# Loading and splitting the second image's patches in free memory, with finer load signals and a different engine for one weight split

### Which function is being tuned?

```python
# tokens: 196 patches of an image, each 768 values, then 77 rows of text behind them
h = concatenate([einsum('bsk,ek->bse', patches, w) + b, txt], axis=1)     # 273 x 512
# attention, one projection for queries and keys, 8 heads of 64
q, v = layernorm(h) @ W_qkv                # split by head
score = -(|q_t|^2 + |q_s|^2 - 2 q_t.q_s);  scale = 1 / (|q| * max|x| + eps)
h = h + softmax(100 * score * scale) @ v @ W_proj + b_proj
# feed-forward with weights merged for each image
x = layernorm(h)
g = mean(relu(x @ gfc1_w.T + gfc1_b) @ gfc2_w.T + gfc2_b)                  # 8 gates
W1m = W1 + sum_e g_e tv_W1[e];  W2m = W2 + sum_e g_e tv_W2[e]              # biases likewise
lng = ln_g + 0.03 * (tv_ln_g - ln_g).sum(0);  lnb likewise
out = layernorm(x + relu(x @ W1m.T + b1m) @ W2m.T + b2m) * lng + lnb;  return h + out
```

### What does the change do?

The second image's patches get staging of their own: raw in `rows[1]`, the parts in the memory of `wg`. Their load is issued right behind the token weights. GpSimd splits them, and also makes the low part of the query weights, which VectorE did. `tv_gain` and `tv_bias` are loaded from ScalarE's queue with a semaphore of their own, `tok_bias` has its own too, and `rows_ld` counts the four other row loads. TensorE begins with three matmuls of the identity and the two sums, and only then the tokens of image 0. ScalarE's copies of the projection and gate weights stand further back.

```diff
@@ buffers
+        second = wg[:].rearrange("p a b c -> p (a b c)")[:, 0:2 * KC * NPATCH]
+        second_parts = second.rearrange("p (r k n) -> p r k n", r=2, k=KC)
+        raw_second = rows[1][:].rearrange("p a b -> p (a b)")[:, 0:KC * NPATCH].rearrange("p (k n) -> p k n", k=KC)
-        ROWS = 16 * 7
+        ROWS = 16 * 4
+        PROJ_LOW, GATE_LOW = 3, 4
@@ SyncE
                     if n == GATE:
-                        sp.wait_ge(w_low, Q + 1)
+                        sp.wait_ge(q_low, 1)
                 load_weights(TOK1)
-                for dst, src in ((tv_gain, tv_ln_g), (tv_bias, tv_ln_b), (gate_bias[:], gfc1_b)):
-                    sp.dma_start(dst, src).then_inc(rows_ld, 16)
+                sp.dma_start(raw_second, x[1]).then_inc(second_ld, 16)
...
-                sp.dma_start(tok_bias[:], tok_b.partition_broadcast(P)).then_inc(rows_ld, 16)
+                sp.dma_start(tok_bias[:], tok_b.partition_broadcast(P)).then_inc(tok_bias_ld, 16)
                 load_weights(Q)
                 load_weights(V)
-                for dst, src in ((proj_bias, b_proj), (norm_gain, ln_g), (norm_bias, ln_b)):
+                for dst, src in ((norm_gain, ln_g), (norm_bias, ln_b), (proj_bias, b_proj)):
                     sp.dma_start(dst[:], src.partition_broadcast(P)).then_inc(rows_ld, 16)
-                load_patches(1)
+                sp.dma_start(gate_bias[:], gfc1_b).then_inc(rows_ld, 16)
                 load_weights(PROJ)
+                load_txt(1, 1)
                 load_weights(GATE)
-                load_txt(1, 1)
@@ GpSimd
+                pool.wait_ge(second_ld, 16)
+                nc.gpsimd.tensor_copy(second_parts[:, 0], raw_second).then_inc(second_high, 1)
+                pool.wait_ge(second_high, 1)
+                nc.gpsimd.tensor_tensor(second_parts[:, 1], raw_second, second_parts[:, 0].bitcast(F32),
+                                        ALU.subtract).then_inc(second_split, 1)
+
+                pool.wait_ge(w_high, Q + 1)
+                nc.gpsimd.tensor_tensor(wq[:, 1], raw_q, wq[:, 0].bitcast(F32), ALU.subtract).then_inc(q_low, 1)
                 pool.wait_ge(v_high, 1)
                 nc.gpsimd.tensor_tensor(wv[:, 1], raw_v, wv[:, 0].bitcast(F32), ALU.subtract).then_inc(v_low, 1)
@@ TensorE
-                        pe.wait_ge(patch_split, t + 2 if (i, p) == (0, 1) else 2 * i + p + 1 + (2 * i + p > 0))
+                        if (i, p) == (0, 1):
+                            pe.wait_ge(second_split, 1)
+                        else:
+                            pe.wait_ge(patch_split, max(2 * i + p, 1))
+                        parts = second_parts if (i, p) == (0, 1) else patches[:]
...
                 pe.wait_ge(id_ready, 3)
-                tokens(0, 0)
-
-                pe.wait_ge(rows_ld, ROWS)
+                for _ in range(EARLY):                     # EARLY = 3
+                    pe.matmul(ps[:, WARM_BANK, :], ident[:], ident[:].unsqueeze(1).to_broadcast([P, 4, P]), start=True, stop=True)
+                pe.wait_ge(tv_norms_ld, 32)
                 pe.matmul(ps[:, NORM_BANKS[0], :], ones[0:E, :], tv_gain, start=True, stop=True)
                 pe.matmul(ps[:, NORM_BANKS[1], :], ones[0:E, :], tv_bias, start=True, stop=True).then_inc(sums_mm, 1)
+                tokens(0, 0)
                 tokens(0, 1)
@@ ScalarE
+                for dst, src in ((tv_gain, tv_ln_g), (tv_bias, tv_ln_b)):
+                    nc.scalar.dma_start(dst, src).then_inc(tv_norms_ld, 16)
                 for n in (TOK0, TOK1, Q):
                     split_high(n)
                 act.wait_ge(w_ld[V], 16)
                 nc.scalar.copy(wv[:, 0], raw_v).then_inc(v_high, 1)
-                act.wait_ge(patch_ld, 32)
-                for t in range(2):
-
-                    act.wait_ge(tok_mm[0], t + 1)
-                    at, n = TILES[t]
-                    nc.scalar.copy(patches[:, 0, :, at:at + n], raw_patches[:, :, at:at + n]).then_inc(patch_high, 1)
                 root_of_variance(0, 0, var1, std1)
-                split_high(PROJ)
-                split_high(GATE)
                 act.wait_ge(xT_free[0], 1)
                 high_part(0, 0, x1T_mm, x1T_high, X1T_BANKS)
+                split_high(PROJ)
                 turned_queries(0, 0, range(HP2))
+
+                act.wait_ge(tok_mm[1], 2)
+                split_high(GATE)
@@ VectorE
-                for n in (TOK0, TOK1, Q):
+                for n in (TOK0, TOK1):
                     split_low(n)
-                for t in range(2):
-                    dve.wait_ge(patch_high, t + 2)
-                    at, n = TILES[t]
-                    dve.tensor_tensor(patches[:, 1, :, at:at + n], raw_patches[:, :, at:at + n],
-                                      patches[:, 0, :, at:at + n].bitcast(F32), ALU.subtract).then_inc(patch_split, 1)
...
-                dve.wait_ge(rows_ld, ROWS)
+                dve.wait_ge(tok_bias_ld, 16)
                 token_statistics(0, 0)
                 first_norm(0, 0)
+                dve.wait_ge(rows_ld, ROWS)
+                dve.wait_ge(second_split, 1)
                 merge_norms()
                 low_part(0, 0, x1T_high, x1T_low, X1T_BANKS)
```

More of the change, by code:

```diff
@@ L173, in prepare_and_attend @@
         rows_ld, gfc2_ld, id_ready, sums_mm, norms_dve = sem("rows_ld"), sem("gfc2_ld"), sem("id_ready"), sem("sums_mm"), sem("norms_dve")
-        ROWS = 16 * 7
+        tv_norms_ld, tok_bias_ld, q_low = sem("tv_norms_ld"), sem("tok_bias_ld"), sem("q_low")
+        second_ld, second_high, second_split = sem("second_ld"), sem("second_high"), sem("second_split")
+        ROWS = 16 * 4
+        PROJ_LOW, GATE_LOW = 3, 4
         patch_ld, patch_high, patch_split = sem("patch_ld"), sem("patch_high"), sem("patch_split")
@@ L203, in prepare_and_attend @@
         GATE_BANKS = [2, 3, 4, 5]
-        WARM_BANK = 0
+        WARM_BANK, EARLY = 0, 3
         PV_BANKS = [2, 3, 4]
@@ L233, in load_patches @@
                     if n:
-                        sp.wait_ge(patch_split, n + (n > 1))
+                        sp.wait_ge(patch_split, n - 1)
                     sp.dma_start(raw_patches[:], x[n]).then_inc(patch_ld, 16)
@@ L296, in split_patches @@
                 def split_patches(n):
-                    pool.wait_ge(patch_ld, 16 * n + 16)
-                    pool.wait_ge(tok_mm[(n - 1) % 2], 2 * ((n - 1) // 2) + 2)
+                    pool.wait_ge(patch_ld, 16 * n)
+                    pool.wait_ge(tok_mm[0], 2 * (n - 1))
                     nc.gpsimd.tensor_copy(patches[:, 0], raw_patches[:]).then_inc(patch_high, 1)
-                    pool.wait_ge(patch_high, n + 2)
+                    pool.wait_ge(patch_high, n)
                     nc.gpsimd.tensor_tensor(patches[:, 1], raw_patches[:], patches[:, 0].bitcast(F32),
@@ L336, in _ @@
                 begin(0, 0)
-                pool.wait_ge(w_low, GATE + 1)
+                pool.wait_ge(w_low, GATE_LOW)
                 nc.gpsimd.memset(v[1][:], 1.0).then_inc(init, 1)
@@ L389, in tokens @@
                                     pe.wait_ge(w_high if r == 0 else w_low, kc // KH + 1)
-                                m = pe.matmul(ps[0:n, tok_banks(i, p)[t], :], patches[:, xk, kc, at:at + n], tok_wT[:, wk, kc, :],
+                                m = pe.matmul(ps[0:n, tok_banks(i, p)[t], :], parts[:, xk, kc, at:at + n], tok_wT[:, wk, kc, :],
                                               start=(r + kc == 0), stop=(r == 2 and kc == KC - 1))
@@ L397, in queries @@
                     if i + p == 0:
-                        pe.wait_ge(w_low, Q + 1)
+                        pe.wait_ge(q_low, 1)
                     for k in range(HP2):
@@ L480, in project @@
                     if i + p == 0:
-                        pe.wait_ge(w_low, PROJ + 1)
+                        pe.wait_ge(w_low, PROJ_LOW)
                     banks, last = proj_banks(i, p), 2 * i + p + 1 == B
@@ L496, in gates @@
                     if i + p == 0:
-                        pe.wait_ge(w_low, GATE + 1)
+                        pe.wait_ge(w_low, GATE_LOW)
                     if j is not None:
```

### What does the profiler show before the change?

One profiled execution on the slowest core, in us unless ns is written; L12 is line 12 of the kernel. 1 busy time (PEld: TensorE's weight loads), 2 busy tenths in 40 slices (PEclk: granted clock), 3 DMA queues, 4 the chain that ended last, 5 costly groups with the idle time before them and its releaser, 6 DMA issues.

```text
span 734.1 us, 13110 instructions; the slowest of 8 cores (726.6 to 734.1 us)
## 1 busy us (share of the span) xinstructions
PE 677.1 (92%) x4736; PEld 620.3 (84%) x4736; DVE 503.9 (69%) x929; ACT 451.9 (62%) x1071; POOL 335.7 (46%) x261
## 2 busy tenths in 40 slices
PE   3788999999999997899999999999999999999980
PEld 2466877887887885799999999999999999999970
DVE  2477475468347536234778998889988899888767
ACT  2362760664286263213777878878788787887561
POOL 0321402212020200202867778787787877878315
PEclk9797999999999899655999999999999999999995
DMA  8900003100200250171856655766556665575103
GB/s 212 272 7 1 0 1 90 46 1 1 100 1 1 87 203 0 33 270 52 296 170 237 218 174 164 243 236 217 178 166 238 235 215 175 168 256 166 52 12 122
DMA packets 25218, 97.54 MB, mean 133 GB/s; under 512 B 3250, under 2 KB 3378, under 8 KB 21826
## 3 DMA queue, kind: packets, MB, share of 16 engines
q1 hardware_dynamic: 25154, 96.71, 40.3%
HBM read 89.98 MB, written 6.72 MB: 132 GB/s over the span
## 4 chain that ended last, share of the span: by engine, by line
PE 54%; DVE 2%; ACT 1%; issue 0%; DVEq 0%
PE ps L1119 25%; PE ps L1132 14%; PE ps L1153 13%; PE ps L1151 1%; PE ps L1177 1%; DVE out_stats L1463 0%; DVE tv_pool L1473 0%; DVE tv L1480 0%; PE ps L1169 0%; ACT sums L1247 0%; DVE products L1487 0%; ACT tv_pool L1235 0%; PE ps L1088 0%; DVE tv L1487 0%; DVE shifts L1458 0%
## 5 line engine op out<-in xcount | busy, mean ns | idle before, releaser
L1332 POOL TENSOR_TENSOR sums<-sums,products 128x512 f32<-128x512 f32 x210 | 273.8, 1330 | 114.1 <-ACT products L1276 102.3
L1119 PE MATMUL ps<-gates,tv 128*128 128x64 f32 x1536 | 192.0, 282 | 0.0
L1119 PEld LDWEIGHTS ps<-gates,tv 128*128 128x128 f32 x1536 | 190.8, 201 | 0.1
L1276 ACT ACTIVATE products<-tv_pool,pool_gates 128x256 f32<-128x256 f32 x420 | 187.4, 505 | 0.3 <-POOL sums L1332 0.3
L1206 ACT CAST w<-ps 128x512 fp32r<-128x512 f32 x98 | 57.5, 587 | 101.5 <-DVE ps L1393 99.4
L1153 PE MATMUL ps<-hid,w 128*128 128x274 f32 x768 | 112.7, 293 | 0.0
L1153 PEld LDWEIGHTS ps<-hid,w 128*128 128x128 f32 x768 | 102.2, 189 | 0.0
L1398 DVE TENSOR_TENSOR w<-ps,w 128x512 fp32r<-128x512 f32 x98 | 67.2, 686 | 23.7 <-ACT w L1206 22.8
L1416 DVE TENSOR_TENSOR acc<-ps,acc 128x546 f32<-128x546 f32 x120 | 83.3, 714 | 0.1
L1393 DVE TENSOR_TENSOR ps<-ps,base 128x512 f32<-128x512 f32 x98 | 67.5, 688 | 19.7 <-PE ps L1119 19.2
L320 POOL TENSOR_TENSOR h<-h,norm_bias 98x512 f32<-98x512 f32 (+1 forms) x12 | 15.0, 1276 | 140.2 <-DVE rows L735 140.2
(11 more groups left out here) (165 smaller groups left out, 931.3 us busy)
## 6 DMA issues: line engine op xcount, KB each, us to landing
tv<-tv_W SPq DMA_DIRECT2D x90, 512.0 KB, 5.7
tv_pool<-tv_W_pool SPq DMA_DIRECT2D x16, 1024.0 KB, 5.5
base<-shared_W SPq DMA_DIRECT2D x16, 512.0 KB, 5.0
raw_patches<-x SPq DMA_DIRECT2D x4, 588.0 KB, 6.0
x_scratch<-xT SPq DMA_DIRECT2D x2, 1096.0 KB, 6.1
x<-x_scratch SPq DMA_DIRECT2D x2, 1096.0 KB, 11.2
v<-w_qkv SPq DMA_DIRECT2D x2, 1024.0 KB, 15.1
tv<-tv_W SPq DMA_DIRECT2D x1, 2048.0 KB, 11.1
```

The costliest lines, as they stand in the source:

```text
L1119: m = pe.matmul(in_bank(c, k)[:, :, n * STRIPE:(n + 1) * STRIPE], lhs, gates[:], start=True, stop=True)
L1276: nc.scalar.activation(products[:, n // 2 % PRODUCTS, k], tv_pool[tc % 2][:, e], ACT.Copy, scale=pool_gates[:, 2 * pair + k, e:e + 1]).the ...
L1332: nc.gpsimd.tensor_tensor(total, total, products[:, m % PRODUCTS], ALU.add).then_inc(pooled, 1)
```

### How long did it take before?

| | |
|---|---|
| runs | 735.85, 737.21, 777.95 us |
| profiled execution, its own time | 735.88 us |
| its span on the slowest core (core 5) | 734.1 us |
| spans of the 8 cores | 726.6 to 734.1 us |
| mean granted clock, core 5 | 0.937 |
| busy share: TensorE, VectorE, ScalarE, GpSimd | 92%, 69%, 62%, 46% |

### Did it help?

The edit hardly moved the run time (-0.4%).

The change made the kernel 0.4% faster: 734.14 us (median of 20 executions, 731.92 to 810.41) against 736.88 us before (median of 20), ratio 0.996 with a 95% interval of 0.9951 to 0.9969. The profiled execution took 734.18 us; its slowest core, core 3, spans 732.4 us. The gain is 2.7 us, where 10 were forecast.

A forecast was written before the change was run, and what follows sets the result against it. It took TensorE, held by loads, as the bound where the change acts. Removing 8.0, about 3 and 2.5 us (13.5) and giving back about 3 starts the queries 10 us earlier: 727 us, between 721.5 and 732.5.

The forecast's parts named there:

- 10 were forecast: Start of image 0's queries: 10 us earlier than the 45.6 us before, reaching the end nearly whole.
- Loads held TensorE between the two images' tokens, and the change takes that away.: Between the two images' tokens: TensorE waits on row loads; the stretch from 24.5 to 32.5 us, 8.0 us, is removed.
- An earlier start of the queries reaches the end nearly whole.: After the queries start: the order of work is unchanged, so nearly all of the 10 us should reach the end.
- The token matmuls go at 0.23 us each, 3 us off for image 0 and 2.5 for image 1.: Token matmuls: 0.23 us each in place of 0.32 and 0.30, saving about 3 and 2.5 us over 33 and 36.
- Three us are given back, and the queries start near 35.5 us.: Ahead of the queries: later value weights delay ScalarE's root and VectorE's merges, about 3 us; start 35.5 us, not 32.
- The sum: Ahead of the queries: 8.0, about 3 and 2.5 us removed, together 13.5, about 3 given back; start 10 us earlier.
- the forecast 30: GpSimd's query split ahead of the queries: as long as its 4.49 us value split, ends near 30 us, does not bind.
- the way to the other side: Through the queries: late weights hold ScalarE and VectorE, a TensorE wait halves the clock for longer; ends at 741 us.
- the forecast 727: Whole kernel: 727 us, 1.4% faster, between 721.5 and 732.5.

### Why was the prediction wrong?

**Loads held TensorE between the two images' tokens, and the change takes that away.** Right. The 8 us from 24.5 to 32.5 us are gone: the tokens of image 1 start at 24.13 us.

**An earlier start of the queries reaches the end nearly whole.** Right only once GpSimd's long operations were out of the way. In the change the queries started 4.3 us sooner at the latest core, and the kernel gained 2.7 us. With GpSimd's split of the value weights held until the rows were normalised, the queries started 6.8 us sooner in the mean and the first scores 3.5. With it held further, until VectorE had made the low part of the turned rows, GpSimd's three bias additions moved as well and TensorE's wait filled with matmuls of the identity, the mean first scores came 9.2 us sooner than before the change, and the cores with a mean granted clock of 0.925 to 0.95 ended at 721.4 us in the median, in place of 731.0.

**The token matmuls go at 0.23 us each, 3 us off for image 0 and 2.5 for image 1.** Half right. Image 1 took 8.49 us for 36, as forecast. Image 0 took 11.13 us, 0.31 each, no better than before: the three early matmuls ended at 6.3 us, the two row loads for the sums came at 9.45, and in the idle stretch the granted clock fell to 0.50, where it stood until after 18 us. Seven early matmuls instead of three brought it to 8.6 to 8.9 us. No cost of it showed at the end: with GpSimd's value split held back in both, the kernel took 731.82 us with seven and 732.05 with three.

**Three us are given back, and the queries start near 35.5 us.** This is the step that failed. They started at 41.2 us on the slowest core. The sum used VectorE's and GpSimd's durations from rows in which the two did not overlap. It checked when GpSimd's query split would end (28.5 us, before the forecast 30), but not what GpSimd does next: its value split ran from 28.48 to 33.15 us and its memset to 36.03, just when VectorE normalised the rows, 7.72 us in place of 1.45. The query split itself held VectorE's variance operation for 1.0 us. With the value split held until the rows were done, and nothing else changed, they took 1.45 to 1.46 us on every core, the queries started at 34.5 to 36.9 us and the kernel took 732.05 us. With only the query split given back to VectorE the value split ran earlier, the rows took 3.4 us, the queries started at 36.1 to 39.1 us and the kernel took 732.87.

This is also what the Trainium skill states (SBUF — State Buffer, "Who interferes with whom"): VectorE and GpSimd share one pair of SBUF ports, held for a whole instruction, and what takes it on VectorE's side are operations such as `tensor_scalar` in a two-port mode, and those with two SBUF inputs while GpSimd reads. The traces agree in both: `tensor_scalar` waited for the split and the memset, 4.40 us in place of 0.5; a merge with two SBUF inputs waited 3.59 us beside the split, while the one with an input in PSUM took 0.68.

**Not in the sum: the clock in the queries.** The prediction named a drop of the clock only as the way to the other side. Waiting for the rows and then for the merges, TensorE sat idle, and its clock stood at 0.50 from 36.3 us into the queries, which took 8.46 us in place of 6.35. A gap filled with identity matmuls, or one cut to 1.5 us, brought back 6.34 us on five cores of eight each; both together did on all eight.

**The main cause.** The change moved VectorE's work 8 us forward, into the time of GpSimd's value split and memset, which it moved 4 us back by putting the query split ahead of them. On the slowest core VectorE lost 7.3 us to GpSimd ahead of the transposes, TensorE 2.1 us more to its halved clock, and of the forecast 10 us 2.7 were left. Three further places came up as GpSimd's work was moved back: the norm merges (2.9 us), the two weight splits (2 us) and the softmax scales (3 to 6 us on some cores). With GpSimd's work off all but the scales of some cores and TensorE's wait filled, with the same values computed, the median core ended at 721.4 us; the change alone ended it at 729.5.

**What stays open.** The whole gain showed in the time of the slowest core in one execution only: with GpSimd's work off every one of these places the kernel took 725.53 us, near the forecast 727, and 735.64 to 739.8 us in the three in which pairs of cores stood at a granted clock of 0.90 to 0.915. With one pair low it took 735.64 us where the kernel before took 743.91 and 744.45, so a gain of 8 us and more was there at an equal clock, by the few executions there are. Why pairs of cores fall to that clock, and whether an earlier start makes it likelier (20 of 34 executions against 10 of 32), is not known.

### What carries over to other kernels?

When a change pulls one engine's work forward, lay its new times beside what GpSimd does then: here VectorE's `tensor_scalar` took its own time plus the rest of GpSimd's running instruction, even at 128x3, and its operations with two SBUF inputs did so beside GpSimd's splits and additions, though not beside a memset (0.68 us). Put GpSimd's long splits, memsets and additions behind a semaphore of the VectorE step that sets the path, and look again for the next collision after each move. With a metric of the slowest core, look at all cores: three experiments moved the median core by 6 to 9.6 us and the median time of the slowest by under 3.

### What did the runs show of the hardware?

- A VectorE `tensor_scalar` got in only behind the last of several GpSimd instructions that followed each other at once: a 128x8 operation took 5.99 us and ended with three additions and a memset. Where the memset waited for a semaphore of the value split, one operation got in between (4.40 us for the first row operation, the second behind the memset). VectorE's `tensor_tensor` with two SBUF inputs did get in between such additions: with the value split behind the rows a weight split passed ahead of the third addition, which took 3.33 us in place of 1.27. What makes the difference is not shown.
- The profile gave TensorE a granted clock of 1.00 over 14 to 17 us in the kernel before, where it issued 8 token matmuls in 3 us, and 0.50 over 13.2 to 17 us after the change, where it issued 10 in 3.8 us. The pace is the same, so the 1.00 there does not go with the pace of the full clock (0.23 us a matmul later on, 0.38 here); why is not shown:

```profile
14.00:17.00 3.00, 3.00 (x8) 2.02 (x9) 1.62 (x1) 0.00 (x0) 0.00 (x0) 1.00 1.02 290
```

- Pairs of neighbouring cores (0 and 1, 2 and 3, 4 and 5, 6 and 7) stood together at 0.81, apart from stretches at 0.50, from about 250 to 410 us or, on one pair, 457, and ended about 12 us later. The Trainium skill (TensorE: Matmul & The Clock Gate, "Seeing it yourself") names a level of 13/16, which is 0.81, for a whole die; the level agrees, the reach does not, since in these runs single pairs fell while the others on their die kept 1.00.
- Some cores escape the half clock at the start of the feed-forward stage and end near 700 us: core 4 of the kernel with the additions moved spans 700.5 us at 0.973, core 5 beside it 721.1. The first 96 matmuls of that stage take 20.74 us on most cores and 10.93 us on those.
